# Graph attention layer: the exponential's bias made on ScalarE instead of VectorE and GpSimd

### What is the reference?

```python
h = x @ W.T                                   # x 4096x256, W 256x256
src = h @ a1
dst = h @ a2
e = leaky_relu(src[:, None] + dst[None, :], negative_slope=0.2)    # 4096x4096
e = where(adj == 0, -9e15, e)                 # adj is int32, 4096x4096
out = layernorm(x + softmax(e, axis=1) @ h)   # over 256 features, eps 1e-5
```

### What was edited?

The bias is `min(nmax - s + 10, 0.2 * nmax - 0.2 * s + 10)`, with nmax the minimum of -d over the row's neighbours. Before, VectorE made it in two 128x1 operations, from two columns that GpSimd had shifted. After, ScalarE makes `top_score = leaky_relu(s - nmax)` ahead of the tile's leaky relu, and `10 - top_score` right after it. The slot of nmax is free again once top_score is made. Tiles 0 and 1, which stand outside the loop, follow the same order.

```diff
-            def shift(cols):
-                nc.gpsimd.tensor_scalar(s_shift[:, cols], s_col[:, cols], -1.0, SHIFT, ALU.mult, ALU.add
-                                        ).then_inc(s_shifted, 1)
-                nc.gpsimd.tensor_scalar(as_shift[:, cols], s_col[:, cols], -ALPHA, SHIFT, ALU.mult, ALU.add
-                                        ).then_inc(s_shifted, 1)
...
+            def top(t):                       # ScalarE
+                r = t % 2
+                act.wait_ge(v_done, t + 1)
+                act.wait_ge(s_copied, t // TP + 1)
+                if t >= 2:
+                    act.wait_ge(ebias_done, t - 1)
+                nc.scalar.activation(top_score[:, r:r + 1], nmax[:, t % NS:t % NS + 1], ACT.Prelu, bias=s_col[:, t:t + 1],
+                                     scale=-1.0, alpha=ALPHA).then_inc(topscore_done, 1)
+
+            def exp_bias(t):                  # ScalarE
+                r = t % 2
+                act.wait_ge(topscore_done, t + 1)
+                if t >= 2:
+                    act.wait_ge(exp_done, t - 1)
+                nc.scalar.activation(ebias[:, r:r + 1], top_score[:, r:r + 1], ACT.Copy, bias=SHIFT, scale=-1.0
+                                     ).then_inc(ebias_done, 1)
...
             for t in range(2, NT):
+                top(t)
                 prelu(t)
+                exp_bias(t)
                 if t >= 3:
                     scaled(t - 3)
                 expo(t)
...
-            def exp_bias(t):                  # VectorE
-                r = t % 2
-                dve.wait_ge(v_done, t + 1)
-                dve.wait_ge(s_shifted, 2 if t < TP else 4)
-                nc.vector.tensor_scalar(eb_neg[:, r:r + 1], nmax[:, t % NS:t % NS + 1], ALPHA, as_shift[:, t:t + 1],
-                                        ALU.mult, ALU.add).then_inc(neg_done, 1)
-                dve.wait_ge(neg_done, t + 1)
-                if t >= 2:
-                    dve.wait_ge(exp_done, t - 1)
-                nc.vector.scalar_tensor_tensor(
-                    out=ebias[:, r:r + 1], in0=nmax[:, t % NS:t % NS + 1], scalar=s_shift[:, t:t + 1],
-                    in1=eb_neg[:, r:r + 1], op0=ALU.add, op1=ALU.min).then_inc(ebias_done, 1)
...
                 low_flipped(t - 1)
-                if t + 1 < NT:
-                    exp_bias(t + 1)
                 if t >= 4:
                     moments(t - 4)
```

More of the change, by code:

```diff
@@ L93, in gat_layer @@
         s_col = sb("s_col", [P, NT], fp32)
-        s_shift = sb("s_shift", [P, NT], fp32)
-        as_shift = sb("as_shift", [P, NT], fp32)
         ident = sb("ident", [P, P], fp32)
@@ L129, in gat_layer @@
         nmax4 = sb("nmax4", [P, 2, 4], fp32)
-        eb_neg = sb("eb_neg", [P, 2], fp32)
+        top_score = sb("top_score", [P, 2], fp32)
         ebias = sb("ebias", [P, 2], fp32)
@@ L175, in gat_layer @@
         s_copied = sem("s_copied")
-        s_shifted = sem("s_shifted")
         hhi_done = sem("hhi_done")
@@ L183, in gat_layer @@
         v_done = sem("v_done")
-        neg_done = sem("neg_done")
+        topscore_done = sem("topscore_done")
         ebias_done = sem("ebias_done")
@@ L424, in _ @@
                 if g == 4:
+                    top(0)
                     prelu(0)
+                    exp_bias(0)
                 elif g == 7:
@@ L431, in _ @@
                     high(0, 1)
+            top(1)
             prelu(1)
+            exp_bias(1)
             expo(1)
@@ L487, in masked_nd @@
                 if t >= NS:
-                    dve.wait_ge(ebias_done, t - NS + 1)
+                    dve.wait_ge(topscore_done, t - NS + 1)
                 nc.vector.tensor_tensor_reduce(
@@ L589, in _ @@
                 elif g == 5:
-                    exp_bias(0)
                     penalty(1)
@@ L596, in _ @@
                 elif g == 12:
-                    exp_bias(1)
                     low(0, 0)
@@ L601, in _ @@
             masked_nd(2)
-            exp_bias(2)
             low(1, 0)
@@ L606, in _ @@
             masked_nd(3)
-            exp_bias(3)
             for t in range(3, NT + 1):
```

### Where does the old version spend its time?

One profiled execution on the slowest core, in us unless ns is written; L12 is line 12 of the kernel. 1 busy time (PEld: TensorE's weight loads), 2 busy tenths in 40 slices (PEclk: granted clock), 3 DMA queues, 4 the chain that ended last, 5 costly groups with the idle time before them and its releaser, 6 DMA issues.

```text
span 466.7 us, 9333 instructions
## 1 busy us (share of the span) xinstructions
PE 439.7 (94%) x3812; PEld 394.4 (85%) x3812; DVE 422.0 (90%) x480; ACT 392.2 (84%) x262; POOL 304.5 (65%) x173
## 2 busy tenths in 40 slices
PE   5987997999999999989999999999999999999994
PEld 5975876999999988878999998988999999889883
DVE  4966999999999999999999999999999999999601
ACT  2936878999999999999999999999999999999600
POOL 0000053347999999998889876777777776669825
PEclk9999899999999999999999999999999999999998
DMA  8991459999999999999999999999999999998971
GB/s 247 404 421 60 82 76 316 270 268 282 277 262 276 280 264 289 260 249 261 285 271 298 263 272 250 266 309 275 280 282 292 270 286 266 270 223 158 181 157 56
DMA packets 164650, 117.33 MB, mean 251 GB/s; under 512 B 147840, under 2 KB 160512, under 8 KB 160512
## 3 DMA queue, kind: packets, MB, share of 16 engines
q1 hardware_dynamic: 163920, 116.67, 97.7%
q10 hardware_dynamic: 688, 0.07, 0.1%
HBM read 75.83 MB, written 4.19 MB: 171 GB/s over the span
## 4 chain that ended last, share of the span: by engine, by line
SPq 47%; DVE 14%; issue 12%; PE 10%; DMA 9%; ACT 6%; POOL 2%; POOLq 0%; DVEq 0%; ACTq 0%
SPq L237 30%; SPq L245 10%; DMA out_dram<-o_sb 5%; DVE e L489 4%; DMA eT<-rows 4%; DVE mask L482 3%; SPq L222 3%; DVE eT L534 2%; SPq L227 2%; ACT e L385 2%; SPq L251 1%; ACT rows L398 1%; DVE h_lo L579 1%; PE ps L660 1%; PE ps L647 1%
## 5 line engine op out<-in xcount | busy, mean ns | idle before, releaser
L311 POOL TENSOR_SCALAR o_sb<-y,mv,rstd 128x256 f32<-128x256 f32 x32 | 117.8, 3681 | 49.7 <-DMA out_dram<-o_sb 45.5
L377 ACT ACTIVATE e<-e,s_col 128x4096 f32<-128x4096 f32 x32 | 118.8, 3714 | 22.8 <-DVE nmax L489 19.7
L306 POOL TENSOR_TENSOR rstd<-veps,powers 128x1 f32<-128x1 f32 x32 | 119.2, 3725 | 24.1 <-DVE veps L545 24.1
L489 DVE CUSTOM_DVE_ANT_0 e<-mask,nd_row 128x4096 f32<-128x4096 bf16 x30 | 133.6, 4453 | 1.0
L722 PE MATMUL ps<-h_hi,eT 128*128 128x256 f16 x560 | 124.0, 272 | 8.5 <-DMA eT<-rows 8.2
L734 PE MATMUL ps<-h_hi,eT 128*128 128x256 f16 x464 | 126.5, 273 | 0.0
L735 PE MATMUL ps<-h_lo,eT 128*128 128x256 f16 x464 | 126.5, 273 | 0.0
L736 PE MATMUL ps<-h_hi,eT 128*128 128x256 f16 x464 | 126.5, 273 | 0.0
L723 PE MATMUL ps<-h_lo,eT 128*128 128x256 f16 x560 | 124.0, 272 | 0.0
L385 ACT ACTIVATE e<-e,ebias 128x4096 f32<-128x4096 f32 x32 | 118.6, 3705 | 0.2 <-DVE ebias L513 0.2
L525 DVE TENSOR_TENSOR rows<-e,rows 128x2048 f16<-128x2048 f32 x33 | 75.6, 2291 | 3.8 <-ACT rows L398 3.8
(11 more groups left out here) (73 smaller groups left out, 406.9 us busy)
## 6 DMA issues: line engine op xcount, KB each, us to landing
e<-in_adj_dram SPq DMA_DIRECT2D x32, 2048.0 KB, 9.1
eT<-in_x_dram SPq DMA_DIRECT2D x8, 512.0 KB, 8.9
xr<-in_x_dram SPq DMA_DIRECT2D x32, 128.0 KB, 8.4
out_dram<-o_sb SPq DMA_DIRECT2D x32, 128.0 KB, 8.5
eT<-rows SPq DMA_TRANSPOSE x66, 5.3
w_sb<-in_L_gnn_W_dram SPq DMA_DIRECT2D x1, 256.0 KB, 3.6
ident<-in_identity_dram ACTq DMA_DIRECT2D x1, 64.0 KB, 6.2
eT<-nd_row SPq DMA_TRANSPOSE x4, 4.8
```

The lines of the kernel that those rows point to most:

```text
L306: nc.gpsimd.tensor_tensor(rstd[:, r:r + 1], veps[:, r:r + 1], powers[:, 1:2], ALU.pow).then_inc(rstd_done, 1)
L311: nc.gpsimd.tensor_scalar(o_sb[:, t % 2, :], y[:, r, :], mv[:, r, 0:1], rstd[:, r:r + 1], ALU.subtract, ALU.mult).then_inc(norm_done, 1)
L377: nc.scalar.activation(w, w, ACT.Prelu, bias=s_col[:, t:t + 1], scale=-1.0, alpha=ALPHA).then_inc(prelu_done, 1)
L489: nc.vector.tensor_tensor_reduce(out=e32[:, t % NS, :], in0=mask[:], in1=nd_row[:], scale=1.0, scalar=3e38, op0=ALU.add, op1=ALU.min, accu ...
```

### How long did it take before?

| what | value |
|---|---|
| median of three runs | 468.86 us (467.22 to 469.13) |
| the profiled execution, time / span | 468.51 us / 466.7 us |
| busy in the whole span: TensorE, VectorE, ScalarE, GpSimd | 439.7, 422.0, 392.2, 304.5 us |
| busy from 300 to 400 us: TensorE, VectorE, ScalarE, GpSimd | 99.22, 98.89, 93.45, 70.90 us |
| granted TensorE clock, mean | 0.992 |

### What did the forecast say?

VectorE was taken as the pace at 12.27 to 12.28 us a tile, with TensorE and the full queue nearly as tight. A third of TensorE's 5.0 us waits returns: 468.86 - 1.5 = 467.4 us, range 464.4 to 469.6 us.

### Faster or slower?

Run time went down by 0.5%.

Over 20 runs of each kernel the ratio of after to before is 0.995, with a 95% interval of 0.9929 to 0.9971. On the 469.0 us median of before that is 469.0 x 0.005 = 2.3 us gained. The medians of all runs are 469.0 us (467.22 to 472.42) and 468.15 us (464.05 to 471.14); the ratio leaves out one slow run of after, at 471.14 us, and the medians do not. The profiled run of after is the fastest of its 20: 464.05 us, span 462.3 us, beside 468.51 and 466.7 us before. So the two traces differ by 4.4 us, and the mean of the runs by about half of that. What the average run of after loses against the profiled one no trace shows.

A forecast was written before the change was run, and what follows sets the result against it.

The forecast's parts named there:

- GpSimd's shifts: GpSimd's column shifts for the bias: said to lie in the prologue, where nobody waits for them long; no gain sized.
- the share of a third: Part of TensorE's 5.0 us of waits for transposed rows expected back, put at 1.5 us.
- VectorE is the pace, and 0.38 us a tile leaves it: Steady part, 85 to 440 us: VectorE sets 12.27 to 12.28 us a tile; afterwards it alone needs about 11.9.
- ScalarE has room for two small activations: ScalarE, each tile: both 128x1 activations cost 0.45 us after overlap, under its 0.90 us of slack.
- The bound: Upper limit of 0.46 us for each new ScalarE activation, from its 128x256 one.
- Less than 28 x 0.38 = 10.6 us comes back: VectorE's saving over the tiles: less than 10.6 us returns, as two others run nearly as tight.
- its waits of 5.0 us are about the limit: TensorE, 99% busy, waits 5.0 us in all for transposed rows; about all that can come back.
- full at 12.49 us a tile: Queue of transposes and adj loads: 237.26/19 = 12.49 us a tile, slower than VectorE; earlier tiles mostly wait longer there.
- The time ends with TensorE's backlog: End of the kernel: TensorE's work cannot shrink, so about its 5.0 us of waits is all that can return.

### Why was the prediction right, and which of its terms were off?

The main cause: VectorE ran at 12.27 us a tile without a pause in the kernel before, and the change takes two operations, 0.38 us a tile, off it. With those two put back as spare work alone, the bias still made on ScalarE, the kernel took 470.56 us, 1.0007 (0.9977 to 1.0037) of before, against 0.995 (0.9929 to 0.9971) for the change: the gain is VectorE's time. GpSimd's shifts and the place where the bias is made show no part in it. Only 2.3 of 10.6 us came back, as TensorE needs 12.23 us a tile and the full SyncE queue, with its transposes and adj loads, about 12.4 us, and neither lost any work.

The forecast was 467.4 us, 1.5 us under before. Measured were 2.3 us in the mean, inside its range. That the size came so near is partly luck: the share of a third that it took had no row behind it (and a third of 5.0 us is 1.7, not 1.5).

**VectorE is the pace, and 0.38 us a tile leaves it.** Right: its period went from 12.28 to 11.89 us, up to about 340 us. It was not the only limit before: halving the adj loads, with VectorE still at 12.27 us, took 0.7% off the old kernel.

**ScalarE has room for two small activations; estimated 0.45 us a tile.** Right in kind, too large in size: from start to start they cost 0.20 + 0.10 us. The bound was taken from a 128x256 activation of 0.46 us. Added alone to the kernel before they gave 1.0012 (0.9982 to 1.0043). The Trainium skill, in "ScalarE: Activation LUTs", section "What ACT_TABLE_LOAD costs", gives about 280 ns plus a part for each element for an activation with a bias per partition, 186 ns with immediates, and an overlap of about 93 ns for neighbours; the trace agrees, with 0.29 and 0.19 us long and 0.20 and 0.10 us apart.

**Less than 28 x 0.38 = 10.6 us comes back, as TensorE is 99% busy; its waits of 5.0 us are about the limit.** Right in mechanism: from 110 to 430 us these waits fell from 5.0 to 0.8 us, TensorE stood still for 5.25 us before and 0.82 us after, the trace is shorter by the same 4.4 us, and ScalarE now waits for TensorE's transposes, 9.2 us in place of 2.1 us, at 12.23 us a tile. With 4 of 96 matmuls a tile left out the new kernel took 462.59 us (0.9837 of before), the old one 468.92 us (0.9964). As a hard limit the 5.0 us do not hold: with half of each adj load left out, and TensorE's work whole, the new kernel took 461.31 us, 0.9802 of before. The 5.0 us leave out a wait of 3.3 us for rows before 110 us; from 60 us on such waits were 8.2 us in all in the old kernel and 1.9 us in the new one with half the loads.

**The SyncE queue, shared by the transposes and the adj loads, is full at 12.49 us a tile, so tiles that are ready earlier mostly wait there longer; a third of the 5.0 us, 1.5 us, comes back.** Right in kind; the third is the mis-sized term: it measured 2.3 us in the mean of the runs (4.4 us between the two traces). The 12.49 us were the mean of 19 tiles, from 167 to 404 us, and mixed two stretches. Over the first four the queue took 12.85 us a tile before and 11.86 us after; there 4.0 us of its lead of 4.6 us arose. Over the other 15 it took 12.39 and 12.40 us, so there a tile that was ready earlier did only wait longer. With half the adj loads left out the two kernels differ by 0.9927 - 0.9802 = 1.25%, 5.9 us; with the full loads by 0.5%, 2.3 us. The 3.6 us between are the queue's share, give or take about 2 us by the intervals. The Trainium skill, in "Perfetto Trace Analysis", section "What "DMA-bound" means", names a solid issuing sequencer as one form of a DMA bound; this case agrees in part: in the old kernel the queue's row is solid from 167 us on, with next to no gap, and halving the loads gained 0.7%, yet taking work off VectorE alone gained 0.5% too.

**The time ends with TensorE's backlog.** The prediction treated TensorE's waits as what sets the end, and their sum did give the difference of the traces. The way to the end is more indirect: the chain that ended last runs from the last tile's transposes in the queue through a store and GpSimd's last layer norms, 18.1 us before and 18.4 us after. What the change moved is the start of the last tile's high-part cast on ScalarE, 435.54 us before and 431.48 us after. TensorE reaches it by holding back ScalarE's last copy of its transposes, which starts at 422.28 us before and at 417.95 us after.

### What carries over to other kernels?

When the busiest engine loses x us a tile, look for the next ones before multiplying by the number of tiles: here VectorE stood at 12.27, TensorE at 12.23 and the full queue at 12.4 us, so 10.6 us of saved work became 2.3 us. A queue's mean period over many tiles is not its rate; split it into stretches, look whether it keeps the same period where the work is ready earlier, and cut its bytes in both kernels and compare the difference. When another engine is busy to within a few us, add up the time that it stands still, from its first tile on: here that sum, from 110 us on, fell by as much as the trace did, 4.4 us. And follow the chain of the last tile: the engine that is busy to the end need not be the one that sets it.

### What was not expected of the hardware?

A transpose issued 2 us behind a 2 MB load held the queue for 7.6 to 8.4 us (before, 230 to 262 us); with the load halved it held it for 2.7 to 3.0 us in the new kernel (248 to 263 us). So here most of the time that a transpose held the queue came from the load ahead of it, and not from its own work.

The new kernel shows a smaller spread with the queue eased or TensorE's work cut, though in few runs: with half the loads 460.53 to 461.71 us in 4 runs and with fewer matmuls 462.22 to 462.83 us in 4 runs, while the full kernels spread over 5 to 7 us in 20 runs. That the spread comes from the queue meeting a full TensorE is not shown: the old kernel with half the loads still spread from 466.38 to 469.62 us in 9 runs, and with fewer matmuls from 466.02 to 470.18 us in 10.
